# Depthwise convolution: the stored rows of a strip split between ScalarE's and GpSimd's queues

**Trace summary.** How to read it: one execution, slowest core, us unless ns; L and a number is a source line. 1 busy time by engine, 2 the same in 40 slices (tenths; PEclk the granted TensorE clock), 3 DMA queues, 4 the chain that set the end, 5 groups by cost and what they waited for, 6 DMA issues and landing times. The chain is left out here.

```text
span 8652.7 us, 169308 instructions
## 1 busy us (share of the span) xinstructions
PE 7759.4 (90%) x49333; PEld 3819.5 (44%) x49333; DVE 6095.5 (70%) x12076; ACT 4991.5 (58%) x7652; POOL 2037.2 (24%) x2885
## 2 busy tenths in 40 slices
PE   2997999999999999997788979998886999979998
PEld 0333555555555555554222225553222444434444
DVE  6346888888888888886444446665454888868887
ACT  1995777777777777776676642222222444434443
POOL 0002444444444444444333322221000000000000
PEclk9997999999999999999999989999888999989999
DMA  7673334433444344431899989999998122112220
GB/s 272 202 211 103 113 113 126 128 113 114 122 129 116 113 117 129 121 114 64 265 286 271 278 243 311 308 309 289 300 304 239 29 58 58 44 44 58 58 58 29
DMA packets 1122689, 1376.95 MB, mean 159 GB/s; under 512 B 122498, under 2 KB 930626, under 8 KB 1103810
## 3 DMA queue, kind: packets, MB, share of 16 engines
q1 hardware_dynamic: 828592, 1049.24, 42.0%
q0 software_dynamic: 43984, 160.45, 6.7%
q10 hardware_dynamic: 250050, 166.55, 6.0%
HBM read 605.70 MB, written 483.26 MB: 126 GB/s over the span
## 5 line engine op out<-in xcount | busy, mean ns | idle before, releaser
L661 DVE TENSOR_REDUCE at_mx<-at_psS 128x2 f32<-128x512 f32 x2888 | 1920.5, 685 | 475.2 <-PE at_psS L484 443.3
L583 ACT ACTIVATE at_pr<-at_psT 128x1024 f32<-128x1024 f32 x1444 | 1441.8, 1027 | 88.0 <-PE at_psT L494 87.5
L484 PE MATMUL at_psS<-at_ks,at_qs 96*128 96x256 bf16 x5776 | 1121.4, 275 | 21.0 <-DVE at_mx L661 7.2
L494 PE MATMUL at_psT<-at_qs,at_ks 98*128 98x256 bf16 x5776 | 873.4, 273 | 15.0 <-ACT at_pr L583 1.4
L1202 PE MATMUL cv_ps<-cv_hin,cv_band 128*128 128x390 f32 x2304 | 775.7, 496 | 78.8 <-POOL cv_band L1190 70.6
L484 PEld LDWEIGHTS at_psS<-at_ks,at_qs 96*128 96x128 bf16 x5776 | 478.5, 98 | 825.4 <-DVE at_mx L661 393.2
L506 PE MATMUL at_psO<-at_pr,at_vs 128*32 128x256 f32 x11552 | 774.1, 385 | 0.0
L1240 DVE TENSOR_TENSOR cv_z<-cv_d,cv_hin 64x1152 f32<-64x1152 f32 x384 | 549.1, 1430 | 295.6 <-ACT cv_d L1219 289.6
L1630 ACT ACTIVATE cl_fsq<-cl_ps_p 128x512 f32<-128x512 f32 x512 | 303.6, 593 | 690.6 <-PE cl_ps_p L1503 690.5
L1319 PE MATMUL ct_ps<-ct_zin,ct_w 96*96 96x512 f32 x1024 | 540.0, 688 | 143.3 <-DMA ct_uin<-summed 141.6
L744 POOL CAST at_parts<-at_rest 128x512 f32 (+1 forms) x361 | 220.5, 611 | 1751.5 <-DVE at_rest L682 1734.1
(11 more groups left out here) (217 smaller groups left out, 13514.7 us busy)
## 6 DMA issues: line engine op xcount, KB each, us to landing
at_qs<-at_parts SPq DMA_DIRECT2D x2166, 64.0 KB, 2.5
at_ks<-at_parts SPq DMA_DIRECT2D x2166, 64.0 KB, 2.5
cv_hin<-hidden SPq DMA_DIRECT2D x192, 594.0 KB, 5.2
hidden_sum<-cv_z ACTq DMA_DIRECT2D x192, 576.0 KB, 6.9
ct_zin<-hidden_sum SPq DMA_DIRECT2D x126, 768.0 KB, 22.9
hidden<-ex_hida SPq DMA_DIRECT2D x72, 1056.0 KB, 5.5
at_ys<-y_normed POOLq DMA_DIRECT2D x152, 384.0 KB, 6.7
stats_xin<-x SPq DMA_DIRECT2D x24, 2048.0 KB, 7.2
```

What stands on the lines that cost most here:

```text
L484: mm = nc.tensor.matmul(psS[:, u % 2, (h % 2) * TOK:(h % 2 + 1) * TOK], qs[0:KQ, m, h, b * TOK + nt * P:b * TOK + nt * P + P], ks[0:KQ, m, ...
L494: mm = nc.tensor.matmul(psT[:, u % 2, h % 2, kt * TOK:(kt + 1) * TOK], ks[0:KM, m, h, b * TOK + kt * P:b * TOK + kt * P + P], qs[0:KM, m, ...
L583: nc.scalar.activation(pr[:, u].rearrange("p h k n -> p h (k n)"), psT[:, u % 2, :, :], ACT.Exp).then_inc(t_exp, 1)
L661: nc.vector.tensor_reduce(mx[:, 2 * hp:2 * hp + 2, b * 2 + nt], psS[:, u % 2, :].rearrange("p (h k) -> p h k", h=2), AX.X, ALU.max).then_i ...
```

**Timings so far.**

| what | before |
|---|---|
| median of 3 executions | 8668.76 us (8653.19 to 8675.72) |
| profiled execution's own time | 8654.24 us |
| its span in the profile | 8652.7 us |
| PE / DVE / ACT / POOL busy over the whole span | 90% / 70% / 58% / 24% |
| convolution in the trace | 5128 to 5962 us, 192 channels |
| load of a channel, `cv_hin` | 594.0 KB, 5.2 us to landing |
| table of a channel, `cv_bandr` | 4 x 32.0 KB, 4.6 us to landing |
| store of a channel, `hidden_sum` | 576.0 KB, 6.9 us to landing |

**Task.**

```python
y = _gelu(y @ fc1_w + fc1_b)                       # (b, h*w, 192)
ymap = y.transpose(0, 2, 1).reshape(b, mlp, h, w)
dw = jax.lax.conv_general_dilated(ymap, dw_w, window_strides=(1, 1), padding=((2, 2), (2, 2)),
                                  dimension_numbers=('NCHW', 'OIHW', 'NCHW'), feature_group_count=mlp)
dw = _gelu(dw + dw_b[None, :, None, None])
y = y + dw.reshape(b, mlp, h * w).transpose(0, 2, 1)
tok2 = y @ fc2_w + fc2_b + tok2
```

**Change tried.** Of each phase's 32 rows only the 28 inner ones are stored in a transfer of their own, so ScalarE's queue issues four transfers of 28 partitions for a channel in place of one of 128. The image's edge rows (rows 0 and 1 of the first strip, 30 and 31 of the last) go out in four transfers of 4 partitions x 512 bytes on GpSimd's queue. GpSimd issues those of channel t-1 in step t, behind the turn of channel t and a wait for VectorE's adds of channel t-1. VectorE waits for both kinds of stores before it overwrites a sum's buffer. The other 16 of a strip's 128 rows are not stored, save the edge rows, and nothing reads them.

```diff
+        EDGES = [(r, 0) for r in range(PAD)] + [(RS - PAD + r, NS - 1) for r in range(PAD)]
+        ZD, ED = PH * 16, len(EDGES) * 16
+        edged = [sem(f"edged{m}") for m in range(U)]
@@ GpSimd
-            pipeline(pool, MLP, U, 0, U, lambda t, m, has: step(t, m, has) if has(t) else None)
+
+            def edges(t, m, has):
+                if has(t):
+                    step(t, m, has)
+                if has(t - 1):
+                    o = (m - 1) % U
+                    after(pool, added, 2, t)
+                    pool.nop().then_inc(e.passed, 1)
+                    for r, k in EDGES:
+                        pool.dma_start(z3[bass.ds(t - 1, 1)].squeeze(0)[r::RS, k, :],
+                                       z[r::RS, o, k].rearrange("p b w -> p (b w)")).then_inc(edged[o], 16)
+            pipeline(pool, MLP, U, 0, U, edges)
@@ ScalarE
-                    nc.scalar.dma_start(z3[bass.ds(t - 1, 1)].squeeze(0), z[:, o].rearrange("p k b w -> p k (b w)")).then_inc(stored[o], 16)
+                    for so in range(PH):
+                        rows = slice(so * RS + PAD, (so + 1) * RS - PAD)
+                        nc.scalar.dma_start(z3[bass.ds(t - 1, 1)].squeeze(0)[rows],
+                                            z[rows, o].rearrange("p k b w -> p k (b w)")).then_inc(stored[o], 16)
             pipeline(act, MLP, U, 0, 1, step)
             for m in range(U):
-                act.wait_ge(stored[m], 16 * (MLP // U))
+                act.wait_ge(stored[m], ZD * (MLP // U))
+                act.wait_ge(edged[m], ED * (MLP // U))
@@ VectorE
                 if has(t - U):
-                    dve.wait_ge(stored[m], 16 * stack_count(t - U, m, U))
+                    dve.wait_ge(stored[m], ZD * stack_count(t - U, m, U))
+                    dve.wait_ge(edged[m], ED * stack_count(t - U, m, U))
```

**Effect.** The kernel now needs 7.2% more time.

| what | before | after |
|---|---|---|
| median of 4 executions each | 8662.30 us | 9304.13 us |
| range | 8653.19 to 8675.72 | 9289.81 to 9307.13 |
| ratio, 95% interval | | 1.0719 [1.0693, 1.0745] |
| convolution stage in the trace | 834 us | 1456 us |

The changed kernel is 642 us slower, and 622 us of that lie in the convolution stage. First the busy times of that stage, which answer to the earlier trace rows; granted clock, DMA share and GB/s stand at the end.

A forecast was written before the change was run, and what follows sets the result against it. The prediction took a GpSimd loop over two channels as the bound: 4.5 + 4.1 + 1.0 + 3.2 = 12.8 us, 6.4 a channel against 4.34, 395 us more over 192 channels, so about 9060 us, range 8970 to 9230.

The forecast's parts named there:

- TensorE bounds the stage, and lighter traffic can give back 58 us at most: Convolution stage: TensorE sets the pace, busy 776 of 834 us; the smaller store can return at most its idle 58 us.
- Where GpSimd waits closes a loop over two channels: GpSimd's program: edge rows of t-1 after VectorE's adds, then turn of t+1; 6.4 us a channel against 4.34.
- the turn had waited only for the load: GpSimd before the change: its turn of the band waited only for the load, and ran ahead.
- The loop's length, 12.8 us: Turn, matmuls, GELU, adds, edge transfers, next turn but one: 12.8 us for two channels, 6.4 us each against 4.34.
- The term from the end of a turn to the GELU: In the loop, from the end of GpSimd's turn to the start of the GELU: 4.5 us.
- the clock as something that could make the time longer: TensorE: if its gaps lower its granted clock, the time is longer than forecast; no size given.
- the sum: The loop's terms: to the GELU 4.5, through the adds 4.1, turn 1.0, edge transfers 3.2, together 12.8 us.
- the upper bound, 9230 us: Whole kernel: top of the predicted range, 8970 to 9230 us.
- the 9060 predicted for the change itself: Whole kernel: 2.06 us more for each of 192 channels, 395 us more, so about 9060 us; slower 0.93.
- The smaller terms: In the loop: GELU start to end of adds 4.1 us, turn 1.0, four edge transfers with addresses 3.2.
- whatever its size: GpSimd's queue: each transfer holds the engine for 0.65 us regardless of size; four take 2.6 us.
- ScalarE's four stores fit, and nobody waits for them: ScalarE's four issues, 0.45 us each, fit its idle time before the next GELU; the stored tile is wanted four channels later.

**Why the prediction had the right loop and too small a time.**

The change made the kernel 642 us slower (8662 to 9304 us, ratio 1.0719), and the main cause is the place of the edge transfers in GpSimd's program: behind a wait for VectorE's sums of channel t-1 and ahead of the turn of the band for channel t+1. That closes a loop over two channels. With the same transfers issued two steps later, for channel t-3, the kernel took 8690.5 us, the same as before (1.0009 [0.9984, 1.0034]).

1. **TensorE bounds the stage, and lighter traffic can give back 58 us at most.** The bound stands, but none of it came. With the edge transfers issued two steps later, out of the loop, the stage moved 283 instead of 304 GB/s, and took 852 us against 834 in the executions profiled. TensorE's idle time there ended mostly on the turn of the band (50 of 64 us, the first channel apart), and so it had before the change (43 of 51). Why the lighter traffic gave nothing back isn't shown.

2. **Where GpSimd waits closes a loop over two channels: right, and shown.** The kernel before with nothing but the wait for the sums of channel t-1 added to GpSimd's program, no transfer behind it, took 8764 us against 8672 (1.0108 [1.0057, 1.0158]), with 9.85 us from one turn to the next but one, against 8.68 us (twice 4.34) before. That the turn had waited only for the load is a small miss: in 14 of 192 steps it had waited for TensorE.

3. **The loop's length, 12.8 us: near the mark at full clock, wrong in the kernel.** This is the step that failed. The term from the end of a turn to the GELU was taken from the trace before at 4.5 us, where TensorE was idle for only 58 us of 834 and its granted clock was 1.00. The loop itself makes TensorE pause for 4.85 us of each pair of channels; after the pause the granted clock was 0.50, and the same term took 5.93 to 7.27 us in two neighbouring pairs (0.13 to the first matmul, then 5.80 and 7.14), and 6.7 on average over the stage. The whole loop took 15.2 us. The mean matmul instruction went from 496 to 597 ns. The prediction named the clock as something that could make the time longer, but put no price on it: the sum has nothing for it, and the upper bound, 9230 us, leaves 170 us. With matmuls that nobody reads put into the pauses, the clock stayed at 1.00, the loop was 12.9 us long on average, and the kernel took 9065 us. That this is so close to the 9060 predicted for the change itself is partly luck, since the other terms' errors cancel (next point) and the added matmuls hold some channels up. The kernel was 239 us faster with them, and the stage 215 (1456 to 1241 us); these matmuls also shortened the turns. In the change's own trace TensorE's busy time for the same instructions grew by 212 us, nearly all of it in the first channel of a pair, which lies on the loop. So the clock cost some 210 to 240 us of the 642. The Trainium skill, TensorE: Matmul & The Clock Gate, HAM oscillation, describes a matmul kernel in which every burst behind a wait for a DMA starts at the lower clock; the trace agrees, with a wait for GpSimd in place of the DMA, and 0.50 at the start of the pair read.

4. **The smaller terms: two too small, one too large.** Between the end of the adds and GpSimd's first transfer 0.73 us pass, for which the sum had left 0.1. The four transfers took 2.30 us with their addresses, in place of 3.2: the small ones, of 2 KB, hold GpSimd for 563 ns, and those from which the time "whatever its size" was read, all of 384 KB, for 644 to 654. The turn on the loop took 1.42 us instead of 0.99, as it began during one of VectorE's adds; the turn of a pair's other channel, which didn't, took 0.65. The Trainium skill, SBUF — State Buffer, Who interferes with whom, says that a VectorE instruction with two inputs in SBUF contends with a GpSimd instruction that reads SBUF. The traces agree: in the kernel before with the wait alone no turn began during an add, and all 192 took 634 to 652 ns.

5. **ScalarE's four stores fit, and nobody waits for them: right.** In the changed kernel ScalarE's idle time before its GELU, 1216 us, ended on TensorE in all but 3 us, and VectorE's before its adds, 944 us, on ScalarE in all but 6.

The measured sums of the stage, step by step: 834 us before, 934 with the wait alone, 1241 with the whole change and the clock held up by unread matmuls, 1456 with the change as it is. So about 100 us are the wait's, about 307 the transfers' inside the loop (96 rounds of 2.30 us are 221 of them; the rest goes to the later first transfer, the longer turns and what the added matmuls held up), and about 215 the clock's.

**What to carry to other kernels.**

What stands behind a wait in an engine's program is tied to that wait: here the wait alone, ahead of the turn of the band, cost 92 us. Before a store is put on a queue whose engine also feeds the bottleneck, follow one round (result, store, next preparation, next use) and divide its length by the channels in it. Here issuing the transfers two steps later, with four buffers for the sums, broke the loop, and the kernel took the same time as before (1.0009). Where a loop makes TensorE pause, price its matmuls at both levels of the clock: here the same loop took 12.9 us on average or 15.2, and the sum held only the first.

**What the runs showed of the hardware that had not been expected.**

- Matmuls that nobody reads, 324 us of them, made the kernel 239 us faster: the granted clock of the stage rose from 0.84 to 1.00. In the kernel before with nothing but the wait added, where TensorE paused for 1.4 to 1.7 us a pair, it stayed at 1.00 without them; in the changed kernel, with pauses of mostly 4.8 us, it fell.
- A transfer of 2 KB issued by GpSimd holds that engine for 563 ns, one of 384 KB for 644 to 654 ns: many small ones on that queue cost by their number.
- From the end of VectorE's adds to GpSimd's first transfer 0.72 to 0.74 us passed in most rounds of the changed kernel; to its next turn, in the kernel before with only the wait added, 0.29 to 0.69 us.
- A turn of the band that began during an add took 1.4 us in the changed kernel and the add no longer than otherwise (both adds 2.74 us). Where an add began during a turn, in the kernel with the unread matmuls, the turn at 5603.99 took 0.66 us and the two adds beside it 3.18.
